# Magnitude sums by quarters of a weight, bias products a round earlier, and unread transposes in three waits, in an eight-batch transformer layer

## The diff under test

The magnitudes are summed over quarters of a weight (512 columns of 128 rows), the four of the first weight in rounds 5 to 8 of batch 1 and the four of the second in rounds 0, 1, 2 and 4 of batch 7, and VectorE adds the four partial sums with a reduction. In the last batch the first two offset products (B 0 and B 1) stand in round 5 and the transposes T 5 and T 6 in round 6; lnb is split two rounds sooner. In batch 1 TensorE does 8, 14 and 8 transposes of the identity that nobody reads, in rounds 1, 3 and 4, before it waits for `probs` or `pt`.

```diff
--- before.py
+++ after.py
@@ -86,7 +86,7 @@
         xn = sb("xn", [P, NQ, D])
         bias1 = xn[:, :, :].rearrange("p n d -> p (n d)")
         bias2 = sb("bias2", [P, D])
-        abs_sum = sb("abs_sum", [P, 2, 2])
+        abs_sum = sb("abs_sum", [P, 2, 4])
         tot_row = sb("tot_row", [2, 8])
         tot = sb("tot", [2, 1])
         tot_diag = sb("tot_diag", [2, 2])
@@ -254,6 +254,8 @@
         o_free = sem("o_free")
         stored = [sem(f"stored{i}") for i in range(4)]
 
+        PRE, FIRST, MID, LATE, LAST, DRAIN = range(6)
+
 
 
         JOBS_AT = {0: [("O", 4, -1), ("Q", 4, 0), ("V", 2, 0)],
@@ -261,12 +263,15 @@
                    2: [("O", 5, -1), ("Q", 6, 0), ("T", 0, 3)],
                    3: [("Q", 7, 0), ("O", 6, -1), ("T", 1, 3)],
                    4: [("O", 7, -1), ("X", 0, 1), ("X", 1, 1), ("O", 0, 0), ("T", 2, 3), ("T", 3, 3)],
-                   5: [("O", 1, 0), ("Q", 0, 1), ("T", 4, 3), ("T", 5, 3), ("T", 6, 3)],
-                   6: [("K", 0, 1), ("Q", 1, 1), ("S", 0, 5), ("T", 7, 3), ("B", 0, 3), ("B", 1, 3)],
+                   5: [("O", 1, 0), ("Q", 0, 1), ("T", 4, 3), ("B", 0, 3), ("B", 1, 3)],
+                   6: [("K", 0, 1), ("Q", 1, 1), ("S", 0, 5), ("T", 5, 3), ("T", 6, 3), ("T", 7, 3)],
                    7: [("O", 2, 0), ("Q", 2, 1), ("V", 0, 1), ("S", 1, 5), ("F", 0, 3), ("B", 2, 3)],
                    8: [("Q", 3, 1), ("O", 3, 0), ("V", 1, 1), ("F", 1, 3), ("B", 3, 3)]}
 
-        SUM_ROUNDS, TERN_ROUNDS, WO_ROUNDS = (1, 2, 3, 4), (0, 1, 2, 3), (5, 7)
+        SUM_AT = [(FIRST, 5), (FIRST, 6), (FIRST, 7), (FIRST, 8), (LATE, 0), (LATE, 1), (LATE, 2), (LATE, 4)]
+        TERN_ROUNDS, WO_ROUNDS = (0, 1, 2, 3), (5, 7)
+
+        BUSY_AT = {1: 8, 3: 14, 4: 8}
         MOMENT_ROUND, SCALE_ROUND, XM_ROUND = 6, 8, 6
         LN_ROUNDS, XN_ROUNDS = {0: (0, 1), 1: (2, 3)}, {2: (0, 1), 3: (2, 3)}
 
@@ -314,7 +319,6 @@
         NEXT_HIS = sum(j[2] == 1 for j in HI_ORDER)
         assert JOBS % JOB_BANKS == 0
 
-        PRE, FIRST, MID, LATE, LAST, DRAIN = range(6)
         ON = {-1: (MID, LATE, LAST, DRAIN), 0: (FIRST, MID, LATE, LAST), 1: (PRE, FIRST, MID, LATE), 3: (LAST,), 5: (LATE,)}
 
         def has(phase, rel):
@@ -613,13 +617,13 @@
 
             def abs_sums(part):
 
-                i, h = divmod(part, 2)
+                i, h = divmod(part, 4)
                 act.wait_ge(w_loaded[i], 16)
                 if i:
-                    act.wait_ge(abs_read, part - 1)
-
-                act.activation(t2T[:, h * KF // 2:(h + 1) * KF // 2, :].rearrange("p k d -> p (k d)"),
-                               w_raw[i][:, h * KF * D // 2:(h + 1) * KF * D // 2], ACT.Abs,
+                    act.wait_ge(abs_read, part - 3)
+
+                act.activation(t2T[:, 2 * h:2 * h + 2, :].rearrange("p k d -> p (k d)"),
+                               w_raw[i][:, h * KF * D // 4:(h + 1) * KF * D // 4], ACT.Abs,
                                accum_out=abs_sum[:, i, h:h + 1]).then_inc(abs_read, 1)
 
             def hi_part(phase, b, job):
@@ -707,8 +711,8 @@
                         weight_hi_part(2)
                         for part in range(4):
                             weight_hi_part(3, part)
-                    if phase == LATE and d in SUM_ROUNDS:
-                        abs_sums(SUM_ROUNDS.index(d))
+                    if (phase, d) in SUM_AT:
+                        abs_sums(SUM_AT.index((phase, d)))
 
             def transposed_hi(n, t):
                 if active(n, t):
@@ -1001,7 +1005,7 @@
                         weight_lo_part(1, 1)
                         weight_lo_part(3, 0)
                         weight_lo_part(3, 1)
-                    if phase == LAST and d == 5:
+                    if phase == LAST and d == 3:
                         dve.wait_ge(v_loaded, 32)
                         dve.tensor_copy(lnb_hi[:, :], lnb[:, :]).then_inc(lnb_ready, 1)
                         dve.wait_ge(lnb_ready, 1)
@@ -1009,9 +1013,9 @@
                            .then_inc(lnb_ready, 1)
                     if phase == FIRST and d in WO_ROUNDS:
                         weight_lo_part(3, 2 + WO_ROUNDS.index(d))
-                    if phase == LATE and d == SUM_ROUNDS[-1] + 1:
-                        dve.wait_ge(abs_read, 4)
-                        dve.tensor_tensor(wsum[:, :], abs_sum[:, :, 0], abs_sum[:, :, 1], ALU.add).then_inc(sums_ready, 1)
+                    if phase == LATE and d == SUM_AT[-1][1] + 1:
+                        dve.wait_ge(abs_read, 8)
+                        dve.tensor_reduce(wsum[:, :], abs_sum[:, :, :], AX_X, ALU.add).then_inc(sums_ready, 1)
                     if phase == LAST and d in TERN_ROUNDS:
                         round_weights(TERN_ROUNDS.index(d))
                     if has(phase, -1) and d == MOMENT_ROUND:
@@ -1130,12 +1134,12 @@
             pe.wait_ge(dist_ready, 1)
             pe.transpose(ps_score[0][:, 0:P], dist_t, ident[:, :]).then_inc(dist_mm, 1)
 
-            def keep_busy(n):
+            def keep_busy(n, place):
 
                 for _ in range(n):
-                    pe.transpose(ps_pt[:, 0, 0:P], ident[:, :], ident[:, :])
-
-            keep_busy(36)
+                    pe.transpose(place, ident[:, :], ident[:, :])
+
+            keep_busy(36, ps_pt[:, 0, 0:P])
 
             def ternary_matmul(dst, terms, first=True, final=True):
 
@@ -1185,8 +1189,10 @@
 
             def outputs_of(phase, b, d):
 
+                pe.wait_ge(y_free, at(b, ROUNDS, 1 + d))
+                if phase == FIRST:
+                    keep_busy(BUSY_AT.get(d + 2, 0), ps_y[:, 0:P])
                 pe.wait_ge(pt_done, at(b, ROUNDS, 1 + d + 1))
-                pe.wait_ge(y_free, at(b, ROUNDS, 1 + d))
                 if d == 0:
                     pe.wait_ge(*job_done(phase, b, "V", 0))
                 elif d in (1, 2, 3):
@@ -1279,12 +1285,14 @@
                         outputs_of(phase, b, d - 2)
                     for job in early_jobs(phase, d):
                         job_product(phase, b, job)
+                    if phase == FIRST and d == 1:
+                        keep_busy(BUSY_AT[d], ps_pt[:, 0, 0:P])
                     if has(phase, 0 if d >= 1 else -1):
                         transpose_probs(b, d - 1)
                     for job in jobs_of(phase, d)[1:]:
                         job_product(phase, b, job)
                     if phase == PRE and d == 4:
-                        keep_busy(10)
+                        keep_busy(10, ps_pt[:, 0, 0:P])
 
             def transposed(n, t):
                 if active(n, t):
```

## The computation

```python
for each of 8 batches of 512 tokens x 256:
    x = x + attention(layernorm(x))      # 16 query heads, 4 key heads of 64, window 64 and 4 sink keys
def ternary_quant(w):
    scale = 1.0 / jnp.clip(jnp.mean(jnp.abs(w)), 1e-05)
    return jnp.clip(jnp.round(w * scale), -1.0, 1.0) / scale
h = layer_norm(layernorm(x), ln1_g, ln1_b)
h = gelu(h @ ternary_quant(w1).T + b1)   # hidden width 1024
out = x + layer_norm(h, ln2_g, ln2_b) @ ternary_quant(w2).T + b2
```

## Baseline

| Quantity | Before |
|---|---|
| profiled execution, its span | 646.79 us, 645.0 us |
| busy: PE, ACT, DVE, POOL | 619.3, 502.9, 489.6, 307.3 us |
| PE waits, 16 to 62 us (batch 1) | 2.7 + 0.9 us for pt, 0.8 for probs, 0.5 for xn, 0.3 for q |
| granted TensorE clock at 40:42, 42:44, 44:46, 46:48 us | 0.83, 0.50, 0.81, 1.00 |
| PE waits, 60 to 110 us | 0.2 us for pt |
| PE waits, 364 to 400 us (batch 7) | 1.6 + 0.9 us for pt |
| PE waits, 432 to 480 us (batch 8) | 3.3 + 1.2 us for pt |
| magnitude sum of half a weight (L621), each of 4 | 1045 ns, and 190 ns to read the accumulator |
| unread transposes of L1136, 46 before 13 us | 273 ns each, starts about 0.12 us apart in such chains |

### Profiler output for the unedited kernel

The page is one execution under the profiler, slowest core; times in us unless marked ns, Lnnn a source line. Parts: engine busy times, 40 slices in busy tenths (PEclk is TensorE's granted clock), DMA queues, the critical chain, the costliest instruction groups (busy, mean ns, idle before and its releaser), DMA issues.

```text
span 645.0 us, 17167 instructions
## 1 busy us (share of the span) xinstructions
PE 619.3 (96%) x4906; PEld 524.0 (81%) x4906; DVE 489.6 (76%) x2463; ACT 502.9 (78%) x1621; POOL 307.3 (48%) x346
## 2 busy tenths in 40 slices
PE   7979999999999999999999999999798999999997
PEld 6757888788787888878888877878677999999886
DVE  7676687678767777776876768787768888888884
ACT  3678777877877786886877887768686999999894
POOL 2343343434434343433435343443336778778774
PEclk9989999999999999999999999999999999999999
DMA  7524010001001000100100010012000000000001
GB/s 204 202 72 143 7 30 26 2 9 46 0 5 33 17 1 19 34 0 5 34 16 4 19 35 2 6 36 91 2 2 9 25 32 25 24 27 30 25 26 41
DMA packets 23610, 21.97 MB, mean 34 GB/s; under 512 B 4928, under 2 KB 22800, under 8 KB 23568
## 3 DMA queue, kind: packets, MB, share of 16 engines
q1 hardware_dynamic: 22752, 19.90, 10.4%
q10 hardware_dynamic: 816, 1.57, 0.7%
HBM read 10.23 MB, written 4.19 MB: 22 GB/s over the span
## 4 chain that ended last, share of the span: by engine, by line
PE 75%; ACT 11%; DVE 8%; issue 4%; POOL 1%; DVEq 0%; ACTq 0%; POOLq 0%
PE ps_job L1151 11%; PE ps_job L1152 9%; PE ps_job L1153 9%; PE ps_score L1170 8%; PE ps_y L1200 8%; ACT probs L658 7%; PE ps_pt L1181 7%; PE ps_z L1144 4%; PE ps_z L1145 4%; PE ps_o L1144 4%; PE ps_o L1145 4%; PE ps_th L1296 4%; ACT y_hi L680 1%; PE ps_tx L1315 1%; DVE probs L878 1%
## 5 line engine op out<-in xcount | busy, mean ns | idle before, releaser
L658 ACT ACTIVATE probs<-probs,neg_max 120x128 f32<-120x128 f32 (+3 forms) x544 | 206.9, 382 | 108.4 <-DVE neg_max L878 108.4
L558 POOL TENSOR_TENSOR probs<-probs,row_rec 120x512 f32<-120x512 f32 (+1 forms) x144 | 136.7, 950 | 268.9 <-DVE row_rec L891 268.9
L658 ACT ACTIVATION_READ_ACCUMULATOR probs<-probs,neg_max 120x1 f32 (+2 forms) x544 | 102.3, 188 | 0.0
L878 DVE CUSTOM_DVE_ANT_0 probs<-ps_score,mask_block 120x128 f32<-120x128 f32 (+1 forms) x416 | 92.5, 281 | 9.7 <-issue 9.7
L583 POOL TENSOR_TENSOR q<-w_raw,gain 128x1024 f32<-128x1024 f32 x32 | 77.0, 2405 | 37.1 <-ACT w_raw L724 37.1
L1200 PE MATMUL ps_y<-pt,v_all 128*64 128x240 f32 (+3 forms) x576 | 71.3, 368 | 11.4 <-ACT pt L670 7.8
L1151 PE MATMUL ps_job<-wo_hi,y_hi 128*128 128x256 f32 x256 | 77.9, 304 | 0.3 <-DVE x_all L855 0.3
L1170 PE MATMUL ps_score<-kb,q 64*120 64x128 f32 (+3 forms) x1088 | 77.8, 281 | 0.4 <-DVE q L827 0.3
L1170 PEld LDWEIGHTS ps_score<-kb,q 64*120 64x120 f32 (+2 forms) x1088 | 64.4, 180 | 15.2 <-issue 9.2
L1153 PE MATMUL ps_job<-wo_hi,y_lo 128*128 128x256 f32 x256 | 71.9, 281 | 0.0
L1152 PE MATMUL ps_job<-wo_lo,y_hi 128*128 128x256 f32 x256 | 71.8, 281 | 0.0
(11 more groups left out here) (152 smaller groups left out, 1539.2 us busy)
## 6 DMA issues: line engine op xcount, KB each, us to landing
x_all<-in_L_attn_X_dram SPq DMA_DIRECT2D x8, 512.0 KB, 3.6
out_dram<-pt SPq DMA_DIRECT2D x32, 128.0 KB, 1.7
w_raw<-in_L_ffn_w_dram SPq DMA_DIRECT2D x2, 1024.0 KB, 7.5
v_all<-v_st SPq DMA_DIRECT2D x16, 112.0 KB
st_wq<-in_L_attn_Wq_dram ACTq DMA_DIRECT2D x1, 1024.0 KB, 6.4
st_wo<-in_L_attn_Wo_dram SPq DMA_DIRECT2D x4, 256.0 KB, 4.6
v_all<-v_st SPq DMA_DIRECT2D x16, 64.0 KB
v_all<-v_all SPq DMA_DIRECT2D x56, 4.0 KB
```

The source lines that it names most:

```text
L558: pool.tensor_tensor(p, p, row_rec[0:un.rows, un.slot, 0:2 * un.groups].unsqueeze(2) .to_broadcast([un.rows, 2 * un.groups, un.keys]), ALU ...
L658: last = act.activation(p, p, ACT.Exp, scale=-1.0, bias=neg_max[0:un.rows, un.slot, 2 * r + g:2 * r + g + 1], accum_out=row_sum[0:un.rows, ...
L878: last = dve.tensor_tensor_reduce(probs[0:un.rows, u // 2 % 3, un.slot, group, 0:un.keys], ps_score[g][0:un.rows, col:col + un.keys], mask ...
```

## Expected

TensorE was taken as the bound, busy 619.3 of 645.0 us. Gains of 0.4 (batch 1), 0.5 (batch 7) and 1.9 us (batch 8), less 0.1, took 648.37 to 645.7 us, range 643.4 to 647.8.

## On the chip

Faster: a run takes 0.56% less time than it did.

The changed kernel took 645.46 us (six runs, 644.90 to 646.07) against 649.39 us for the kernel before (six runs, 647.71 to 650.55; three of them are the runs whose median was 648.37 us). The ratio is 0.9944 (0.9925 to 0.9964): 3.9 us faster by the medians, where 2.7 us were forecast. The profiled executions differ by far less: 646.79 and 646.07 us, spans of 645.0 and 644.3 us. That gap between 3.9 and 0.7 us is what the experiments had to explain.

The account below looks back on a forecast made before the run.

Parts of the forecast that it names:

- The sum: Whole kernel: 0.4 us from batch 1, 0.5 from batch 7 and 1.9 from batch 8, less 0.1, taken from 648.37 us.
- Batch 8, forecast 1.9 us: Last batch: bias additions leaving the chain before the maxima give 1.4 us, fewer weight transposes to copy out perhaps 0.5.
- the second term: Batch 8: two weight transposes fewer to copy out ahead of ScalarE's exponentials shorten TensorE's 1.22 us wait by perhaps 0.5 us.
- the fuller round 5: Batch 8, round 5: a little, with no separate size given, is taken off the 1.9 us gain.
- Batch 1, forecast 0.4 us net: Batch 1: unread transposes fill TensorE's wait and keep the clock up; after partial return and losses, 0.4 us gained.
- the 1.7 us of lost work: Batch 1, behind the 2.33 us wait for pt: clock near 0.5 for about 3.7 us costs TensorE some 1.7 us.
- 0.7 forecast: After batch 1's slow clock: of VectorE's 1.28 us wait for the Q product, 0.7 us is gained at the next maxima.
- The 0.2 us for the quarters in batch 1: Batch 1: first weight's quarters add about 0.65 us of ScalarE to each of four rounds, counted as a 0.2 us loss.
- Batch 7, forecast 0.5 us: Batch 7: the sum ahead of xt_hi shrinks from 1.14 to 0.65 us, giving 0.5 us.
- VectorE's hole: Batch 7, ahead of TensorE's 1.6 us wait: a 2.22 us VectorE hole that nothing in the profile released stays.

## Afterwards

### Why the prediction was right, and where it was not

The time was right: 645.7 us was forecast, in 643.4 to 647.8 us, and 645.46 us was measured. Against the kernel before, at 649.39 us, the gain was 3.9 us and not the 2.7 us forecast, and it is made up differently. 1.0 us lies between executions with the same mean granted clock of 0.997 (645.63 against 646.67 us), and the rest comes because the changed kernel has fewer short stretches at half clock. In the profiles a mean clock of 0.997 goes with one such stretch and 0.992 with three; most executions of the kernel before have 0.992 or less (39 of 59), those of the changed kernel 0.997 (five of six) or 1.000. That 645.7 us was met so closely is in part luck. The sum was priced from an execution with one low stretch and expected it to go. Between such executions the gain is 1.8 us (644.90 us, the one at 1.000, against 646.67) and not 2.7; the low stretches that the sum left out made up for it.

**The main cause.** The offset products B 0 and B 1 of the last batch a round sooner, with the weight transposes T 5 and T 6 behind them, carry most of it: with that part alone the kernel took 645.91 us against 649.28, ratio 0.9953 (0.9935 to 0.9971), which is 3.4 us of the 3.9. It acts in two ways. First, TensorE reaches the value product of round 8 of the last batch 0.8 us sooner (20.28 us from the scores of round 5, before 21.10). Second, its wait there falls from 2.44 us to 1.3 us, and the clock behind it is then not lowered. In three of four profiles with the old order and an empty wait the granted clock fell to 0.50, the lower of the two levels (1.2 GHz), and the next 12.19 us took 13.6 to 13.8 us; in none of three profiles with the new order. With the long wait kept and only filled with 14 transposes, the stretch took 12.18 us at a clock of 1.00 in the one profile taken. Its times, 647.89 us against 649.34, ratio 0.9989 (0.9972 to 1.0007), do not exclude zero, but none of its 12 executions has a mean clock under 0.994, and 14 of the 23 of the kernel before beside them have 0.992 or less: filling this one wait takes low stretches away. The offset products alone do the same (one of seven executions at 0.992 or less, 18 of 24 before). They gain 1.2 us at equal clock (645.70 against 646.88 us at 0.997), 0.8 of which is the sooner product; and they have 1.26 low stretches fewer on average (1.57 against 2.83, counted from the mean clocks), at 1.3 us each by the times of the kernel before: an estimate of 1.6 us. Together that is 2.8 us of the 2.95 between the means (646.15 and 649.10). The 3.4 us between the medians are more because a median jumps from one number of low stretches to another.

The Trainium skill ("TensorE: Matmul & The Clock Gate", What's actually happening) says that the clock is gated between two levels only. The profiles agree: 2 us wholly inside one level show 0.50 or 1.00. It also says that the number of slow matmuls at the start of a kernel differs between runs of the same kernel. Here the like is seen in the middle of one: the unchanged kernel showed one low stretch in one profile (646.79 us) and three in another (649.37 us).

**Batch 8, forecast 1.9 us.** The mechanism was right: the bias additions, 1.40 us on VectorE, left the chain between the moments and the maxima of round 7, ScalarE's wait for these maxima fell from 3.54 to 1.23 us, and TensorE's from 2.44 to 1.28. The step that failed is the second term, that with two weight transposes fewer to copy out the other wait, of 1.22 us, would shrink by perhaps 0.5 us, with only "a little" taken off for the fuller round 5. That wait grew to 1.79 us. The products B 0 and B 1, 2.0 us on TensorE, replaced T 5 and T 6, 1.0 us, ahead of the scores of round 6, which started 6.54 us after those of round 5 in place of 5.58; VectorE's maxima came later, and ScalarE waited 1.70 us for them where it had waited 0.25. The direct gain was therefore 0.8 us and not 1.9. What the prediction left out, the clock behind the longer wait, gave about 1.5 us more in executions in which it had fallen.

**Batch 1, forecast 0.4 us net.** That the transposes fill the wait and that the clock stays up was right: 1.00 at 42 to 44 us, before 0.50. (The clock was low for 3.4 us by the stretches of 2 us, not for the 3.7 us that the prediction read; the 1.7 us of lost work come out of 3.4.) That most of the 1.7 us of clock would not come back was right too, as ScalarE and VectorE set the next pt: 0.67 us at the start of batch 2, against 0.7 forecast. The 0.2 us for the quarters in batch 1 was wrong; they cost nothing there (the four rounds took the same time to 0.01 us with them and without). With the transposes alone the kernel took 647.45 us against 649.28, ratio 0.9975 (0.9959 to 0.9991), 0.6 to 2.7 us. But with everything else of the change in and only the transposes left out, it took 645.74 us, and with them 645.46: in the whole change they are worth 0.3 us, not separable from the noise. By the mean clocks the transposes save 1.8 low stretches per execution alone (1.0 against 2.8) and 0.8 beside the other parts (0.8 against 1.7), which is why they do more alone. Why more than the one stretch of batch 1 goes when they stand alone is open.

**Batch 7, forecast 0.5 us.** Right in kind: VectorE's hole stayed (2.2 to 2.4 us in all eight profiles) and so did the wait of 1.6 us behind it. In the kernel with everything but the transposes, whose batch 7 has the quarters and no low stretch, it took 0.5 us less (405.51 against 405.95 us at the scores of round 8, from 353.70 against 353.64 at those of round 0). The path was the forecast one: the copy xt_hi starts 0.61 us after the magnitude sum ahead of it, before 1.03 us (the prediction had 1.14 and 0.65), and a later wait of TensorE for pt falls from 0.90 to 0.49 us. With the quarters alone the kernel took 648.99 us against 649.28, ratio 0.9988 (0.9973 to 1.0003), so this can hardly be seen in the time; at equal mean clock it is 0.2 us (eight executions at 0.992) to 0.6 us (two at 0.997). The first profile hid a cost here as well: behind this wait four profiles of eight have a low stretch, which lengthens round 4 from 8.3 us to between 9.8 and 10.0 us and costs 0.8 to 1.1 us by round 8. The change does nothing to that wait, and its own profile has the stretch.

**The base.** The sum started from 648.37 us, the median of three runs, with a profile at 646.79 us. Runs of the kernel before range from 646.4 to 650.9 us. The profile was of an execution near the fast end, with one low stretch, so it could not show what the stretches of batches 7 and 8 cost.

### What to carry to other kernels

When the profiled execution is faster than every timed one, as here (646.79 us against a lowest of 647.71 in the runs at hand then), look at the mean granted clock and profile once more before pricing anything: what is missing from the profile may be what the change removes. Where the times of a kernel come in steps with its mean clock, as here (646.67, 648.42, 649.35 and 650.60 us), compare executions with the same mean clock to see the direct gain, and count how many there are at each to see the rest. A wait of TensorE can be priced as its length and a possible half-clock stretch behind it, here 1.4 to 1.6 us in batch 8 and 0.5 to 1.1 us in batches 1 and 7, so shortening the longest waits is worth more than their length. Where jobs change places between rounds, count the difference of their lengths on TensorE in the round that gets the longer one: here 1 us of it undid half of the direct gain.

### What the runs showed of the hardware that was not expected

The same program had its clock lowered at one place in one execution and at three in another. Behind the wait of 2.3 to 2.4 us in batch 1 or the next one, five of six unfilled executions had a low stretch; behind the wait of 1.6 us in batch 7, four of eight; behind the wait of 2.4 to 2.5 us in batch 8, three of four; behind 1.3 us there, none of three. Filled waits kept 1.00 in all three profiles that had one. The profiles alone do not prove the filling, since one empty wait of 2.33 us in batch 1 and one of 2.44 us in batch 8 were followed by full clock as well. The mean clocks of the timed executions bear it out: with the wait of batch 8 filled, none of 12 has 0.992 or less, with nothing changed 14 of 23; with the waits of batch 1 filled, none of 12, with nothing changed 18 of 24.

VectorE has a hole of 2.2 to 2.4 us with no releaser between two maxima of round 3 of batch 7 in all eight profiles, whatever was changed around it. In each of them a packet of 8 KB of the DMA queue q14, which carries instructions, starts 0.45 to 0.47 us after the hole opens (before: hole from 374.47 to 376.69 us, packet at 374.92). That points to the loading of instructions, which was not tested.
